# Rotary keys projected four heads at a time, even and odd members apart, and laid out by DMA

## The edit

The k part of a layer is projected in two steps per chunk in place of four. A step takes four heads: one matmul makes the even members (the first rotary halves) of all four, the next the odd members, from weights that are reordered before the launch. VectorE multiplies the two banks by the two tables with the cosine, and then again, with the result's banks swapped, by the two with the sine; GpSimd adds the two products over both banks. The result lies in another order of channels than attention wants, so it is written to a tensor in memory and read back into kT by a second transfer. The q part keeps its plain and turned form, in four steps per chunk, now after k. ScalarE squares both banks of a k step in one operation. A layer has twelve steps; the tables that place the other work are redrawn for that. The tables of a layer grow from four rows of 640 to six, the turned weights shrink by half, C of the scan is loaded in two alternating pieces, and the next layer's weights are loaded one norm earlier. Some buffers now share space (oT with the products, the softmax buffers with the squares).

```diff
@@ -74,8 +74,10 @@
 NWIN = OWN // WIN
 CWIN = CW // WIN
 ATILES = AW // P
-BLOCKS = 2 * PAIRS
+QUADS = PAIRS // 2
+BLOCKS = QUADS + PAIRS
 SQUARES = 2 * PAIRS
+ROTS = 2
 STEPS = NC2 * BLOCKS
 CCOLS = [(WIN - HALO, CW), (CW, AW)]
 FCOLS = [(WIN, CW), (CW, AW)]
...
@@ -136,18 +138,18 @@
 FFN_IN_ATTN = {7: [("wo", 0, 0)], 8: [("dev", 0, 0)], 9: [("var", 0, 0)], 11: [("norm", 0, 0)]}
 FFN_BETWEEN = [[("ag", 0, 0), ("wo", 1, 0), ("ag", 0, 1), ("ag", 0, 2), ("dev", 1, 0), ("w2", 0, 0), ("var", 1, 0)],
                [("ag", 0, 0), ("wo", 1, 0), ("ag", 0, 1), ("dev", 1, 0), ("ag", 0, 2), ("var", 1, 0), ("w2", 0, 0)]]
-FFN_IN_PROJ = {0: [("norm", 1, 0)], 1: [("ag", 1, 0)], 3: [("ag", 1, 1)], 4: [("ag", 1, 2)], 6: [("w2", 1, 0)]}
-
-
-VALUES_AT = {8: (0, 1), 9: (2,), 10: (3,), 11: (4,)}
-ACT_NORM_AT = 8
-DVE_NORM_AT = {9: (0, 1), 10: (2, 3)}
-QUERY_NORMS_AT = 12
-INV_AT = {12: (0, 1), 13: (2, 3)}
-SCALED_AT = {13: (0, 1), 14: (2, 3)}
+FFN_IN_PROJ = {0: [("norm", 1, 0)], 1: [("ag", 1, 0)], 2: [("ag", 1, 1)], 3: [("ag", 1, 2)], 5: [("w2", 1, 0)]}
+
+
+VALUES_AT = {6: (0, 1), 7: (2, 3), 8: (4,)}
+ACT_NORM_AT = 6
+DVE_NORM_AT = {7: (0, 1), 8: (2, 3)}
+QUERY_NORMS_AT = 9
+INV_AT = {9: (0, 1), 10: (2, 3)}
+SCALED_AT = {10: (0, 1), 11: (2, 3)}
 LATE_INV_AT = {1: range(0, 4)}
 
-PREPARE_AT = range(11, 17)
+PREPARE_AT = range(7, 13)
 
 WO_BANKS = (5, 4)
 W2_BANKS = (3, 5)
...
@@ -271,11 +274,11 @@
             return slice(2 * k, 2 * k + 2)
 
         def layer_weights(take):
-            return {"qkv": take(3 * INNER), "rot": take(2 * INNER), "o": take(PAIRS * D), "1": take(2 * HID),
-                    "2": take(FB * D), "tables": take(4 * AW)}
+            return {"qkv": take(3 * INNER), "rot": take(INNER), "o": take(PAIRS * D), "1": take(2 * HID),
+                    "2": take(FB * D), "tables": take(6 * AW)}
 
         used[0] = 0
-        first_weights = sb("first_weights", [P, 3 * INNER + 2 * INNER + PAIRS * D + 2 * HID + FB * D + 4 * AW])
+        first_weights = sb("first_weights", [P, 4 * INNER + PAIRS * D + 2 * HID + FB * D + 6 * AW])
         taken = [0]
 
         def take_first(n):
...
@@ -296,11 +300,15 @@
         qbd = carve(PAIRS * (NWIN + 1) * P).rearrange("p (a w n) -> p a w n", a=PAIRS, w=NWIN + 1)
         kT = carve3(PAIRS, AW)
         vtok = carve3(NWIN, INNER)
-        oT = carve3(PAIRS, OWN)
-        qrot = carve(4 * CW).rearrange("p (s a n) -> p s a n", s=2, a=2)
-        qcos, qsin = qrot[:, :, 0, :], qrot[:, :, 1, :]
-        qsq = carve3(SQUARES, CW)
-        ex, pT, pr = (carve3(2, BANK) for _ in range(3))
+        parts_all = carve(8 * CW)
+        parts = parts_all.rearrange("p (s t a n) -> p s t a n", s=2, t=2, a=2)
+        qcos, qsin = parts[:, :, 0, 0, :], parts[:, :, 0, 1, :]
+        oT = parts_all[:, 0:PAIRS * OWN].rearrange("p (a n) -> p a n", a=PAIRS)
+        rot = carve(ROTS * 2 * CW).rearrange("p (s a n) -> p s a n", s=ROTS, a=2)
+        squares_all = carve(max(SQUARES * CW, 6 * BANK))
+        qsq = squares_all[:, 0:SQUARES * CW].rearrange("p (a n) -> p a n", a=SQUARES)
+        ex, pT, pr = (squares_all[:, 2 * BANK * k:2 * BANK * (k + 1)].rearrange("p (a n) -> p a n", a=2)
+                      for k in range(3))
         nlog = carve(CW)
         ninv = carve(CW)
         nrest = carve(CW)
...
@@ -379,7 +398,9 @@
             sp.wait_ge(s["b_out"], 16)
             def c_load(k):
                 states = slice(k * C_PIECE, (k + 1) * C_PIECE)
-                sp.dma_start(C_up[:, states, :], c_rows[states].unsqueeze(0).broadcast_to([P, C_PIECE, UPRIGHT]))\
+                if k >= 2:
+                    sp.wait_ge(s["hc_ok"], (k - 1) * C_PIECE)
+                sp.dma_start(C_up[:, k % 2], c_rows[states].unsqueeze(0).broadcast_to([P, C_PIECE, UPRIGHT]))\
                     .then_inc(c_in[k], 16)
 
             for G in range(2):
@@ -392,15 +413,34 @@
                 sp.wait_ge(s["dbu_ok"], HALVES * (G - ROWS_B + 1))
                 sp.wait_ge(s["dbp_ok"], G - ROWS_B + 2)
                 b_load(G)
-                if G % C_PIECE == ROWS_B and G // C_PIECE + 1 < C_PIECES:
+                if G % C_PIECE == C_PIECE - 1 and G // C_PIECE + 1 < C_PIECES:
                     c_load(G // C_PIECE + 1)
 
-            sp.wait_ge(s["batch_ok"], NC2)
+            sp.wait_ge(s["x1_ok"], NC2)
             for dst, src in layer_loads(1):
                 sp.dma_start(dst, src).then_inc(weights_in[1], 16)
 
 
+            def rotated_out(l, ch, Q):
+
+                width = CCOLS[ch][1] - CCOLS[ch][0]
+                sp.wait_ge(s["raw_ok"], STEPS * l + BLOCKS * ch + Q + 3)
+                sp.dma_start(rotated[l, ch, Q, :, 0:width].rearrange("(p a) n -> p a n", a=2),
+                             rot[:, Q, :, 0:width]).then_inc(rot_out[ch][Q], 16)
+
+            def rotated_in(l, ch, Q):
+
+                c0, c1 = CCOLS[ch]
+                sp.wait_ge(rot_out[ch][Q], 16 * (l + 1))
+                sp.dma_start(kT[:, 2 * Q:2 * Q + 2, c0:c1],
+                             rotated[l, ch, Q].rearrange("(a r) n -> r a n", a=2)[:, :, 0:c1 - c0]).then_inc(k_in[ch][Q], 16)
+
             for l in range(LAYERS):
+                for ch in range(NC2):
+                    for Q in range(QUADS):
+                        rotated_out(l, ch, Q)
+                    for Q in range(QUADS):
+                        rotated_in(l, ch, Q)
                 sp.wait_ge(s["v_ok"], ATILES * (l + 1) + 2)
                 sp.dma_start(vtok[0:WIN, 1:NWIN:2, :], vtok[WIN:P, 0:NWIN - 1:2, :]).then_inc(s["v_moved"], 16)
                 sp.dma_start(vtok[WIN:P, 1:NWIN:2, :], vtok[0:WIN, 2:NWIN:2, :]).then_inc(s["v_moved"], 16)
@@ -619,14 +659,14 @@
 
                 ch, j = st // BLOCKS, st % BLOCKS
                 c0, c1 = CCOLS[ch]
-                col = (j // PAIRS) * INNER + (j % PAIRS) * P
+                col = 2 * j * P if j < QUADS else INNER + (j - QUADS) * P
                 if j == 0:
                     pe.wait_ge(s["hs_ok"], NC2 * l + ch + 1)
                 pe.wait_ge(s["halves_ok"], STEPS * l + st + 1)
                 bank = 2 * (st % 2)
                 pe.matmul(ps[:, bank, 0:c1 - c0], w_qkv[l][:, col:col + P], hs[:, c0:c1], start=True, stop=True)
-                pe.matmul(ps[:, bank + 1, 0:c1 - c0], w_rot[l][:, col:col + P], hs[:, c0:c1],
-                          start=True, stop=True).then_inc(s["qk_ps"], 1)
+                other = w_qkv[l][:, col + P:col + 2 * P] if j < QUADS else w_rot[l][:, col - INNER:col - INNER + P]
+                pe.matmul(ps[:, bank + 1, 0:c1 - c0], other, hs[:, c0:c1], start=True, stop=True).then_inc(s["qk_ps"], 1)
 
             def values(l, t):
 
...
@@ -635,16 +675,26 @@
                 pe.matmul(ps[:, 6 + n % 2, :], hs[:, t * P:(t + 1) * P], w_qkv[l][:, 2 * INNER:],
                           start=True, stop=True).then_inc(s["v_ps"], 1)
 
-            def norms(l, st):
-
-                ch, kind = st // BLOCKS, st % BLOCKS // PAIRS
-                first = st - st % PAIRS
-                pe.wait_ge(s["sq_ok"], STEPS * l + first + PAIRS + 2)
+            def k_norms(l, ch):
+
+                pe.wait_ge(s["sq_ok"], STEPS * l + ch * BLOCKS + QUADS + 2)
                 width = CCOLS[ch][1] - CCOLS[ch][0]
-                for hp in range(PAIRS):
-                    mm = pe.matmul(ps[hp * GRP:(hp + 1) * GRP, 4 + ch, 0:width], heads[:, kind, :],
-                                   qsq[:, (first + hp) % SQUARES, 0:width], start=(kind == 0), stop=(kind == 1),
-                                   skip_group_check=True)
+                for half in range(2):
+                    for Q in range(QUADS):
+                        mm = pe.matmul(ps[Q * GRP:(Q + 1) * GRP, 4 + ch, 0:width], heads[:, 0, :],
+                                       qsq[:, 2 * Q + half, 0:width], start=(half == 0), stop=(half == 1),
+                                       skip_group_check=True)
+                mm.then_inc(s["ss_ps"], 1)
+
+            def q_norms(l, ch):
+
+                pe.wait_ge(s["sq_ok"], STEPS * l + (ch + 1) * BLOCKS + 2)
+                width = CCOLS[ch][1] - CCOLS[ch][0]
+                for a in range(2):
+                    for Q in range(QUADS):
+                        rows = slice((QUADS + Q) * GRP, (QUADS + Q + 1) * GRP)
+                        mm = pe.matmul(ps[rows, 4 + ch, 0:width], heads[:, 1 + a, :], qsq[:, PAIRS + 2 * Q + a, 0:width],
+                                       start=(a == 0), stop=(a == 1), skip_group_check=True)
                 mm.then_inc(s["ss_ps"], 1)
 
             def query_norms(l, ch):
...
@@ -909,10 +962,16 @@
             def squares(l, st):
                 n = STEPS * l + st
                 act.wait_ge(s["qk_ps"], n + 1)
-                if n >= SQUARES:
-                    act.wait_ge(s["ss_ps"], (n - SQUARES) // PAIRS + 1)
+                K, j = n // BLOCKS, n % BLOCKS
+                if K:
+                    act.wait_ge(s["ss_ps"], 2 * K if j >= QUADS else 2 * K - 1)
```

(119 more changed lines are left out.)

11 lines of the change are left out of this document (6 added, 5 removed).

## The program it belongs to

```python
def rotate_half(x):
    x1, x2 = jnp.split(x, 2, axis=-1)
    return jnp.concatenate([-x2, x1], axis=-1)
...
    h = shift_token(x)
    qkv = h @ wqkv
    q, k, v = jnp.split(qkv, 3, axis=-1)
    ...
    q = l2norm(q) * qs
    k = l2norm(k) * ksc
    q = q * cos * scale + rotate_half(q) * sin * scale
    k = k * cos / scale + rotate_half(k) * sin / scale
    o = local_attention(q, k, v)
    x = x + o @ wo
    # then shift, layer norm, w1, a * gelu(g), w2
```

## Baseline

| | |
|---|---|
| Time, three runs | 509.74 us median (508.82 to 519.01) |
| Profiled execution | 507.01 us, span 505.2 us on the slowest core |
| Busy share | DVE 83%, PE 81%, ACT 69%, POOL 67% |
| Scan L1183 | DVE 181.4 us; POOL injection L1442 244.1 us |
| Spans of the cores | 501.3 to 505.2 us, granted clock 0.956 to 0.969 |

### One profiled run, no edit

The page is one execution under the profiler, slowest core; times in us unless marked ns, Lnnn a source line. Parts: engine busy times, 40 slices in busy tenths (PEclk is TensorE's granted clock), DMA queues, the critical chain, the costliest instruction groups (busy, mean ns, idle before and its releaser), DMA issues. The chain is left out here.

```text
span 505.2 us, 7097 instructions; the slowest of 8 cores (501.3 to 505.2 us)
## 1 busy us (share of the span) xinstructions
PE 408.8 (81%) x2128; PEld 251.7 (50%) x2128; DVE 419.3 (83%) x823; ACT 347.5 (69%) x598; POOL 340.2 (67%) x204
## 2 busy tenths in 40 slices
PE   8897367777777777777777777788998988998985
PEld 5644344444444444444444444456556876556763
DVE  1748999999999999999999999945677856677843
ACT  2159378888888888888888888942565832535831
POOL 2330499999999999999999999942542324342310
PEclk9899569999999999999999999997997999997999
DMA  8601574443634646535335434003330000030000
GB/s 216 197 0 26 185 152 123 150 125 124 147 126 123 150 126 133 139 126 146 125 125 148 127 124 125 2 0 124 106 84 1 2 1 1 1 85 0 3 0 23
DMA packets 17032, 46.96 MB, mean 93 GB/s; under 512 B 2402, under 2 KB 5140, under 8 KB 16740
## 3 DMA queue, kind: packets, MB, share of 16 engines
q1 hardware_dynamic: 16532, 46.11, 32.2%
q0 software_dynamic: 176, 0.33, 0.4%
q10 hardware_dynamic: 288, 0.08, 0.1%
HBM read 44.11 MB, written 0.57 MB: 88 GB/s over the span
## 5 line engine op out<-in xcount | busy, mean ns | idle before, releaser
L1442 POOL TENSOR_TENSOR arena<-arena 128x1712 f32<-128x1712 f32 x63 | 244.1, 3875 | 0.0
L1183 DVE TENSOR_TENSOR_SCAN arena<-ps,arena 128x580 f32<-128x580 f32 x128 | 181.4, 1417 | 0.1
L866 ACT ACTIVATE ps<-arena 128x1024 f32<-128x1024 f32 x128 | 143.3, 1119 | 38.1 <-DVE arena L1183 32.8
L567 PE MATMUL ps<-ident,arena 128*128 128x128 f32 x512 | 83.5, 286 | 66.2 <-DVE arena L1183 50.2
L574 PE MATMUL ps<-arena,ident 128*128 128x512 f32 x256 | 132.0, 598 | 0.5 <-ACT arena L876 0.5
L567 PEld LDWEIGHTS ps<-ident,arena 128*128 128x128 f32 x512 | 54.9, 143 | 129.8 <-DVE arena L1183 102.9
L876 ACT ACTIVATE arena<-ps,arena 128x256 f32<-128x256 f32 x256 | 105.0, 460 | 1.2 <-PE ps L567 1.1
L1174 DVE SCALAR_TENSOR_TENSOR arena<-ps,arena 128x444 f32<-128x444 f32 x128 | 76.8, 600 | 0.6 <-issue 0.4
L1500 POOL TENSOR_TENSOR arena<-arena 128x512 f32<-128x512 f32 x18 | 18.7, 1041 | 39.4 <-DVE arena L1309 39.4
L1165 DVE TENSOR_TENSOR arena<-ps,arena 128x168 f32<-128x168 f32 x128 | 41.9, 329 | 0.1
L574 PEld LDWEIGHTS ps<-arena,ident 128*128 128x128 f32 x256 | 39.2, 193 | 1.2 <-ACT arena L876 1.2
(11 more groups left out here) (197 smaller groups left out, 573.4 us busy)
## 6 DMA issues: line engine op xcount, KB each, us to landing
arena<-b_rows SPq DMA_DIRECT2D x64, 512.0 KB, 4.2
arena<-c_rows SPq DMA_DIRECT2D x8, 272.0 KB, 6.9
arena<-arena SPq DMA_DIRECT2D x4, 512.0 KB, 5.6
first_weights<-in_k_tables SPq DMA_DIRECT2D x1, 1280.0 KB
arena<-in_k_tables SPq DMA_DIRECT2D x1, 1280.0 KB
first_weights<-in_ffn_wqkv SPq DMA_DIRECT2D x1, 768.0 KB
arena<-in_ffn_wqkv SPq DMA_DIRECT2D x1, 768.0 KB
xT<-in_x SPq DMA_DIRECT2D x2, 256.0 KB, 5.0
```

The lines of the kernel that those rows point to most:

```text
L567: mm = pe.transpose(bank[:, b * DI + m * P:b * DI + (m + 1) * P], hst[G % STATES][:, m, tokens], ident[:])
L866: act.activation(decay(m), steps[:, m, :], ACT.Exp, scale=A[:, m, G:G + 1]).then_inc(s["da_ok"], 1)
L1183: dve.tensor_tensor_scan(hst[G % STATES][:, m, :], decay(m)[:, WARM:], dBu[G % 3][:, m, WARM:], start[:, G % 2, m:m + 1], ALU.mult, ALU.ad ...
L1442: pool.tensor_tensor(dBu[G % 3][:, :, EARLY:], du[:, :, EARLY:], row, ALU.mult).then_inc(s["dbp_ok"], 1)
```

## A guess before measuring

TensorE was taken to hold the two projection stages, with VectorE setting the pace in each layer's first chunk. Gains of 1.0 + 2.2 + 1.5 = 4.7 us took 509.7 to 505 us, range 500 to 511.

## On the chip

The edit cost 0.66% of the run time.

The kernel got slightly slower: 511.66 us median of nine runs against 509.74 us before, ratio 1.0066 (95% interval 1.0051 to 1.0081), that is 3.4 us. 4.7 us less had been forecast. The profiled execution took 511.11 us (507.01 us before), with a span of 509.3 us on the slowest core.

A forecast was written before the change was run, and what follows sets the result against it.

The forecast's parts named there:

- The first step that failed: First chunk of each layer's projections: VectorE, 8.5 us against TensorE's 6.6 us, sets the pace; gain about 0.5 us each.
- The second step that failed: Second projection chunk, with values and norms on TensorE: gives back 2.2 us in layer 1, 1.5 us in layer 0.
- At most 4.4 us a layer leave TensorE: Projection stages: four of sixteen steps go per layer, at about 1.1 us each; 8.8 us in all at most.
- The strongest way to the other side: Last k chunk lands late, attention waits 4 us in each layer, VectorE hides the projection gain entirely; about 514 us.
- the forecast 5 to 6 us: k's round trip through memory: two pieces in series take about 5 to 6 us; the cost should stay hidden.
- a quarter of 512 KB: Assumed size of k's transfer pieces, scaled from a 512 KB transfer inside the core that lands in 5.6 us.

## Afterwards

### Why the prediction was wrong

The forecast was 4.7 us less; measured were 3.4 us more, and the time, 511.66 us, lay just above the range of 500 to 511 us.

**The main cause.** In layer 1 the last normalization of the previous layer's feed-forward stands behind the products of the first projection step in VectorE's list, and TensorE waits for it. The change put two products there in place of one, and behind them a wide add of GpSimd that held that normalization up. TensorE's wait for it grew from 0.71 to 2.09 us, and the first chunk of the stage from 15.21 to 17.00 us at full clock. On top of that TensorE's clock fell to 0.50 (the lower of its two levels) for 3.4 us on all eight cores of the profiled run somewhere in this stage, on two of them twice, and on none before. One such stretch costs about 1.7 us: 18.64 against 17.00 us in the first chunk, 13.21 against 11.52 us in the second. Together the stage took 37.5 us in place of 33.9 us. With the normalization moved ahead of the products, and nothing else, the changed kernel took 507.08 us, 4.4 us less, the time of the kernel before (ratio 0.9979, 0.9955 to 1.0002), with a wait of 0.20 us, a first chunk of 15.25 us, and half clock on two cores of eight. Over the executions that enter the ratios the mean granted clock was 0.957 in the changed kernel, 0.963 with that piece moved and 0.961 before. The same move in the kernel before changed nothing that could be measured (ratio 0.9993).

**How the 1.8 us divide.** A second product alone, put into the kernel before, cost the chunk 0.60 us on undisturbed cores. In the changed kernel the add cut to 32 columns gave back 0.67 us (17.00 to 16.33), and one product left out gave back 0.84 us. The rest, 0.3 to 0.5 us, was not isolated.

**The first step that failed: in the first chunk of a layer VectorE sets the pace, so almost nothing is gained, about 0.5 us each.** It weighed busy times, 8.5 us of VectorE against 6.6 us of TensorE, and asked only for throughput; and the window that it read for layer 1, 422.8 to 450 us, begins behind the wait for the normalization. In the whole first chunk of the kernel before TensorE was busy 13.82 of 15.21 us and VectorE 10.21; in the changed kernel 12.69 and 10.95 of 17.00. Neither was full: the chunk is a chain of waits, and what counts is where in VectorE's list a piece of that chain stands. Leaving out eight products, 6.0 us of VectorE's work, made the changed kernel 1.8 us faster; moving one piece made it 4.4 us faster. Layer 1's first chunk lost 1.8 us at full clock where 0.5 us of gain was forecast, and the stretch at half clock, which no term held, another 1.7 us. Layer 0's first chunk, with no such normalization in it, gained about 1.1 us (11.4 to 10.3 us, medians, both with a stretch at half clock).

**The second step that failed: the second chunk, full of TensorE's work, gives back nearly its two steps, 2.2 us in layer 1 and 1.5 us in layer 0.** It gave back nothing: 18.86 us against 18.72 us in layer 1, 18.8 against 18.5 us in layer 0. The two steps did go, but TensorE's smaller matmuls took their place. The second chunk of layer 1 on the slowest core (matmuls overlap, so the groups add up to more than the busy time), before, with L645 the norms and L672 the inverse norms spread over k's rows:

```profile
L672 PE MATMUL ps<-arena,unhead 32*128 32x260 f32 x8 | 1.6, 426 | 0.0
L645 PE MATMUL ps<-arena,heads 128*32 128x320 f32 x16 | 1.5, 445 | 0.5 <-ACT arena L915 0.5
L645 PE MATMUL ps<-arena,heads 128*32 128x260 f32 x8 | 0.6, 395 | 0.0
```

and after:

```profile
L723 PE MATMUL ps<-arena,unhead 32*128 32x260 f32 x8 | 2.3, 402 | 0.1
L684 PE MATMUL ps<-arena,heads 128*32 128x320 f32 x8 | 1.3, 438 | 0.0
L696 PE MATMUL ps<-arena,heads 128*32 128x320 f32 x8 | 1.3, 438 | 0.5 <-ACT arena L974 0.5
L696 PE MATMUL ps<-arena,heads 128*32 128x260 f32 x8 | 1.1, 388 | 0.0
```

The projections fell from 11.6 to 8.9 us, the norms rose from 2.1 to 3.7 us and the inverse norms, of which two in a row now read the same group of 32 rows, from 1.6 to 2.3 us, and TensorE was busy 18.23 of 18.86 us against 18.03 of 18.72 us. VectorE's delays do not explain it: with GpSimd's add of k cut to 32 columns, or with one product of k left out, the norm ended 0.85 us earlier, but the chunk was only 0.18 us shorter. With the norms made over four groups of rows at the chunk's end TensorE was busy 1.4 us less, but then waited 1.82 us for the norm's last piece, and the chunk took 19.20 us. Whether another placement would give the two steps back was not run.

**At most 4.4 us a layer leave TensorE.** Too large for the same reason. Eight norm matmuls over four groups of rows took 0.65 us (260 columns) and 0.75 us (320); over two groups they take 1.07 and 1.27 us, about 1.8 us a layer in all. The Trainium skill (TensorE: Matmul & The Clock Gate, Part 3: Packing small matmuls) says that small matmuls at different tile positions of the array run at the same time. The trace agrees: eight of 438 to 445 ns each would take 3.5 us one after another, and took 0.75 us over four groups and 1.27 us over two.

**The wait that was feared did not come.** The strongest way to the other side was k arriving late from memory. Its pieces of 320 columns took 2.3 us out and 3.6 us back, 5.9 us together, and no wait for them shows on the path. That this lies in the forecast 5 to 6 us is luck: they hold 320 KB each, not a quarter of 512 KB. The loss came another way.

**The blocked operations.** The normalization took 1.12 us beside the wide add and 0.45 us without one, the second of the four small operations behind the norms 1.54 and at most 0.49 us. The Trainium skill (SBUF — State Buffer, Who interferes with whom) says that a VectorE operation with two inputs in the core's memory contends with a GpSimd instruction that reads there, and that one in a two-port mode does too, where whoever issues first blocks the other for the whole instruction. The trace agrees: in both cases the add started first, and the operation ends just behind it, at 423.96 us behind an add that ends at 423.78 us (core 0), and at 445.36 behind 445.08 us (core 3).

### What to carry to other kernels

When a step is made fewer and fatter, look in each in-order engine for pieces of another chain that stand behind it: the first step of a stage is where a doubled operation costs most. Put the piece with the long chain first, even where it interrupts the batch. Count what the new layout does to the engine's small operations too: here norms and inverse norms over fewer groups of rows took 2.3 us more of TensorE in one chunk, as much as the two steps were to give. And count a wide GpSimd operation as a block for VectorE's memory-only operations that come behind its start, here of up to 1.0 us, and a wait of TensorE as longer than it is, since its clock may fall behind it.

### What the runs showed that was not expected

A wait of 2.09 us of TensorE in layer 1's first chunk went with half clock inside that chunk on five of eight cores, and on seven of eight with the norm matmuls made together; waits of 0.20 to 1.42 us never did there, in the other six kernels. It is not a sufficient condition, as the remaining cores show. The lighter load of TensorE does not do it alone: with the normalization moved ahead TensorE was busy 12.83 us in the chunk, against 12.69 us in the changed kernel, and on no core did the clock fall there. These counts come from one profiled execution of each kernel.

Relief in one stage was partly lost in another: with one product of k left out, six cores of eight had a stretch of 6.8 us at half clock in layer 0's attention, and the stage from the first scores to layer 1's projections took 42.3 us where the changed kernel took 39.4 us.

A third clock appeared, 0.81, neither of the two levels. It is in the changed kernel's profiled execution during the prologue, on all cores (windows, core 0),

```profile
46.00:52.00 6.00, 5.45 (x30) 4.62 (x28) 5.14 (x5) 5.94 (x8) 0.00 (x0) 0.81 0.21 47
```

and on one pair of cores in the profiled execution of the kernel before with two extra products. The Trainium skill (TensorE: Matmul & The Clock Gate, Part 1) tells of a peak-current limiter that takes a whole die to this level; here the level held cores 0 and 1 from 425 us on, while 2 and 3 of the same die had none of it, so the trace does not agree on the die. That the limiter set it is not shown. Why all four executions of that kernel had such slower pairs stays open.
